# Attention with a tile's output products and gate issued one step later

### What is the reference?

```python
x = x + xattn(layernorm(x), ctx)      # both layers; layer 1 normalises q and k by their RMS
# xattn
q, k, v = h @ Wq, ctx @ Wk, ctx @ Wv  # by head; k and v heads are repeated in groups
attn = softmax(q @ k.T * scale)       # layer 0: with a mask on the context
out = (attn @ v) @ Wo
# the mixture of experts that follows reads layernorm(x) and its gate logits
logits = layernorm(x) @ gate.T
```

### What was edited?

A tile's output products, its result's norm and its gate move one step later on every engine. In step t TensorE now issues the scores of t+1, the result transposes and gate of t-2, the x transposes of t+2, the probability transposes of t, and then the outputs of t-1. VectorE copies the logits of t-2 behind the two passes over the scores of t+1 (`shift`). Tile t's rows of x are loaded a second time, into `res`, for the addition of the residual. Loads and splits of `v` move by a step, and two steps are taken out of the loop at its start and end.

```diff
 def tiles(eng, step):
-    step(0, 0, 0, NT)
-    with eng.Fori(0, B - 1) as b:
+    for t in range(TB + 1):
+        step(t, t % TB, t // TB, NT - t)
+    with eng.Fori(1, B - 1) as b:
...
+        res = sb("res", [P, 2, D])
...
# sync engine
+            def load_residual(t, par):
+                sp.dma_start(res[:, par], x_in[bass.ds(t * P, P), :]).then_inc(s_res[par], 16)
...
+                if not isinstance(t, int) or t > 0:
+                    keep_rows(t - 1)
+                if left >= 2:
+                    load_residual(t + 1, (j + 1) % 2)
...
# tensor engine, step
                     scores(t + 1, jn, bn, 0)
-                prob_transposes(t)
-                if not first:
-                    result_transposes(t - 1)
+                if not first and not second:
+                    result_transposes(t - 2)
                 if left >= 2:
                     scores(t + 1, jn, bn, 1)
-                if not first:
-                    gate_products(t - 1)
+                if not first and not second:
+                    gate_products(t - 2)
                 if left >= 3:
                     transposes(t + 2)
-                outputs(t, j, b)
+                prob_transposes(t)
+                if not first:
+                    outputs(t - 1, (j - 1) % TB, b - (1 if j == 0 else 0))
...
             tiles(pe, step)
-            result_transposes(NT - 1)
-            pe.wait_ge(s_y, NT + 1)
+            result_transposes(NT - 2)
+            gate_products(NT - 2)
+            outputs(NT - 1, TB - 1, B - 1)
+            result_transposes(NT - 1)
             gate_products(NT - 1)
...
# scalar engine
-                split_p(t)
                 if not isinstance(t, int) or t > 0:
-                    result_copy(t - 1)
+                    split_p(t - 1)
+                if not isinstance(t, int) or t > 1:
+                    result_copy(t - 2)
...
             tiles(act, step)
+            result_copy(NT - 2)
+            split_p(NT - 1)
             result_copy(NT - 1)
...
# vector engine
-            def add_output(t, j):
+            def add_output(t, j, b):
                 dve.wait_ge(s_o, t + 2)
                 dve.wait_ge(s_store, 16 * (t + 1))
-                dve.tensor_tensor(y[:], x[:, j, :], o_ps[:], ALU.add).then_inc(s_y, 1)
+                dve.wait_ge(s_res[j % 2], 16 * (2 * b + j // 2 + 1))
+                dve.tensor_tensor(y[:], res[:, j % 2, :], o_ps[:], ALU.add).then_inc(s_y, 1)
...
-                split_p(t)
                 if not isinstance(t, int) or t > 0:
-                    keep_logits(t - 1)
+                    split_p(t - 1)
...
                 if left >= 2:
                     shift(t + 1)
+                if not isinstance(t, int) or t > 1:
+                    keep_logits(t - 2)
...
-                add_output(t, j)
-                result_norm(t)
+                if not isinstance(t, int) or t > 0:
+                    add_output(t - 1, (j - 1) % TB, b - (1 if j == 0 else 0))
+                    result_norm(t - 1)
...
             tiles(dve, step)
+            keep_logits(NT - 2)
+            split_p(NT - 1)
+            add_output(NT - 1, TB - 1, B - 1)
+            result_norm(NT - 1)
             keep_logits(NT - 1)
```

More of the change, by code:

```diff
@@ L512, in attend @@
         s_y = sem("y")
+        s_res = [sem(f"res{i}") for i in range(2)]
         s_store = sem("store")
@@ L550, in _, with keep_rows @@
             sp.sem_inc(s_store, 16)
+            def load_residual(t, par):
+                sp.dma_start(res[:, par], x_in[bass.ds(t * P, P), :]).then_inc(s_res[par], 16)
+            def keep_rows(t):
+                sp.wait_ge(s_y, t + 2)
+                sp.dma_start(x_out[bass.ds(t * P, P), :], y[:]).then_inc(s_store, 16)
+                sp.wait_ge(s_xn2, t + 1)
+                sp.dma_start(xn_out[bass.ds(t * P, P), :], xn2[:]).then_inc(s_keep, 16)
             if mask is not None:
@@ L559, in _ @@
             load_v(0)
+            load_residual(0, 0)
             def step(t, j, b, left):
-                if left >= 4 and not isinstance(t, int):
+                if left >= 4 and (not isinstance(t, int) or t >= 1):
                     sp.dma_start(x[:, (j + 3) % TB], x_in[bass.ds((t + 3) * P, P), :]).then_inc(
@@ L570, in step @@
                     load_a(b + 1)
+                if j == 2 and left >= 3:
                     for half in range(2):
@@ L579, in step @@
                                  ).then_inc(s_zeroed, 16)
[L580 to L583, removed]
+                if not isinstance(t, int) or t > 0:
+                    keep_rows(t - 1)
+                if left >= 2:
+                    load_residual(t + 1, (j + 1) % 2)
             tiles(sp, step)
+            keep_rows(NT - 1)
             sp.wait_ge(s_store, 16 * (NT + 1))
@@ L595, in transposes @@
                 pe.wait_ge(s_xlo, t + 1)
-                if not isinstance(t, int) or t >= 3:
-                    pe.wait_ge(s_xT2, t - 2)
+                if not isinstance(t, int) or t >= 4:
+                    pe.wait_ge(s_xT2, t - 3)
                 for c in range(KC):
@@ L669, in step @@
                 first = isinstance(t, int) and t == 0
+                second = isinstance(t, int) and t == 1
                 if left >= 2:
@@ L673, in step @@
                     scores(t + 1, jn, bn, 0)
+                if not first and not second:
+                    result_transposes(t - 2)
+                if left >= 2:
+                    scores(t + 1, jn, bn, 1)
+                if not first and not second:
+                    gate_products(t - 2)
+                if left >= 3:
+                    transposes(t + 2)
                 prob_transposes(t)
                 if not first:
-                    result_transposes(t - 1)
-                if left >= 2:
-                    scores(t + 1, jn, bn, 1)
-                if not first:
-                    gate_products(t - 1)
-                if left >= 3:
-                    transposes(t + 2)
-                outputs(t, j, b)
+                    outputs(t - 1, (j - 1) % TB, b - (1 if j == 0 else 0))
             pe.wait_ge(s_ident, 16)
@@ L751, in step @@
                         query_squares(t + 1, lambda i: split_a(b + 1, i))
-                    elif j == 0:
+                    elif j == 1:
                         query_squares(t + 1, lambda i: split_v(b, i))
@@ L768, in step @@
                     exps(t + 1)
-                if not normed and j == TB - 1 and left >= 2:
+                if not normed and j == 0 and (not isinstance(t, int) or t > 0):
                     for i in range(PARTS):
-                        split_v(b + 1, i)
+                        split_v(b, i)
             if normed:
@@ L1008, in step @@
                     normalise(t + 1)
-                result_power(t)
-                if left >= 2 and not normed and j == TB - 1:
-                    split_v(b + 1)
+                if not isinstance(t, int) or t > 0:
+                    result_power(t - 1)
+                if not normed and j == 0 and (not isinstance(t, int) or t > 0):
+                    split_v(b)
             pool.memset(power[:], -0.5).then_inc(s_rstd, 1)
@@ L1037, in _ @@
             tiles(pool, step)
+            result_power(NT - 1)
 def route(nc, tag, logits, weight, slot, block_expert, load_weights, split_high, split_low, clear_lap):
```

### What did one profiled run look like?

The page is one execution under the profiler, slowest core; times in us unless marked ns, Lnnn a source line. Parts: engine busy times, 40 slices in busy tenths (PEclk is TensorE's granted clock), DMA queues, the critical chain, the costliest instruction groups (busy, mean ns, idle before and its releaser), DMA issues. The chain is left out here.

```text
span 2093.3 us, 32467 instructions
## 1 busy us (share of the span) xinstructions
PE 1836.7 (88%) x9426; PEld 1567.4 (75%) x9426; DVE 1294.0 (62%) x1896; ACT 848.8 (41%) x1304; POOL 730.3 (35%) x488
## 2 busy tenths in 40 slices
PE   7679999499799998895968999999959889999798
PEld 5457777388688887894646888888748788888798
DVE  2267676533699999453646554555343389999755
ACT  1133322122588887221224232323112178888521
POOL 0033332322355554220006353434242145555322
PEclk9989999699899999997999999999969999999999
DMA  8843451289322321467772313130049812232255
GB/s 287 261 154 144 175 182 64 87 296 321 130 71 70 132 70 65 144 198 277 209 226 81 111 36 111 36 114 25 21 160 315 316 54 70 89 119 74 71 178 174
DMA packets 175678, 299.22 MB, mean 143 GB/s; under 512 B 15234, under 2 KB 67074, under 8 KB 173314
## 3 DMA queue, kind: packets, MB, share of 16 engines
q1 hardware_dynamic: 131458, 248.13, 35.1%
q0 software_dynamic: 10368, 33.56, 5.0%
q10 hardware_dynamic: 33792, 16.78, 2.8%
HBM read 183.86 MB, written 114.56 MB: 143 GB/s over the span
## 5 line engine op out<-in xcount | busy, mean ns | idle before, releaser
L1601 POOL TENSOR_TENSOR m_gu_lo<-m0w_gu,m_gu_hi 128x704 fp32r<-128x704 f32 x80 | 155.1, 1939 | 156.0 <-ACT m_gu_hi L1430 155.9
L1601 POOL TENSOR_TENSOR m_gu_lo<-m1w_gu,m_gu_hi 128x704 fp32r<-128x704 f32 x80 | 154.0, 1925 | 157.5 <-ACT m_gu_hi L1430 157.5
L1430 ACT ACTIVATE m_gu_hi<-m1w_gu 128x704 fp32r (+1 forms) x160 | 126.3, 793 | 31.4 <-PE m1e_gu_ps L99 27.3
L1430 ACT ACTIVATE m_gu_hi<-m0w_gu 128x704 fp32r (+1 forms) x160 | 126.2, 793 | 30.6 <-PE m0e_gu_ps L99 26.1
L1583 POOL DMA_INDIRECT sorted_rows<-m_src,m_slot x64 | 61.9, 968 | 156.6 <-DMA m_src<-xn 133.3
L97 PE MATMUL t_s_ps<-t_a_hi,t_x_hi 128*128 128x512 f32 x256 | 107.5, 420 | 7.5 <-DVE t_z L846 5.4
L1503 DVE TENSOR_TENSOR m_gu_lo<-m0w_gu,m_gu_hi 128x704 fp32r<-128x704 f32 x80 | 106.8, 1335 | 6.9 <-ACT m_gu_hi L1430 6.8
L1503 DVE TENSOR_TENSOR m_gu_lo<-m1w_gu,m_gu_hi 128x704 fp32r<-128x704 f32 x80 | 106.0, 1326 | 7.9 <-ACT m_gu_hi L1430 7.9
L97 PE MATMUL t_q_ps<-t_wq_hi,t_x_hi 128*128 128x512 f32 x256 | 102.7, 401 | 5.8 <-ACT t_qsq L713 4.1
L97 PE MATMUL t_o_ps<-t_v_hi,t_p_hi 128*128 128x512 f32 x256 | 105.3, 411 | 2.3 <-DVE logits L877 1.9
L97 PE MATMUL m1e_gu_ps<-m_gu_hi,m1e_xT 128*128 128x352 f32 x312 | 105.1, 337 | 0.6 <-DVE m_gu_lo L1503 0.6
(11 more groups left out here) (350 smaller groups left out, 5325.0 us busy)
## 6 DMA issues: line engine op xcount, KB each, us to landing
expert_rows<-m_y SPq DMA_DIRECT2D x78, 256.0 KB, 2.0
v<-p_v_st SPq DMA_DIRECT2D x64, 256.0 KB, 4.1
a<-p_a_st ACTq DMA_DIRECT2D x64, 256.0 KB, 5.6
a_raw<-a SPq DMA_DIRECT2D x32, 512.0 KB, 6.4
v_raw<-v SPq DMA_DIRECT2D x32, 512.0 KB, 8.9
m_src<-xn SPq DMA_DIRECT2D x64, 256.0 KB, 4.6
m_res<-x SPq DMA_DIRECT2D x64, 256.0 KB, 6.2
m0w_gu<-in_gu SPq DMA_DIRECT2D x9, 1408.0 KB, 7.9
```

The lines of the kernel that those rows point to most:

```text
L1430: act.activation(gu_hi[:, c], gu_raw(e, c), ACT.Copy).then_inc(s_guhi, 1)
L1601: pool.tensor_tensor(gu_lo[:, c], gu_raw(e, c), gu_hi[:, c].bitcast(F32), ALU.subtract).then_inc(s_gulo[1], 1)
```

### How long did it take before?

| | before |
|---|---|
| time, median of 3 runs | 2094.68 us (2091.42 to 2096.96) |
| span of the profiled execution | 2093.3 us |
| mean granted TensorE clock | 0.951 of full speed |
| TensorE busy (PE) | 1836.7 us, 88% |
| VectorE busy (DVE) | 1294.0 us, 62% |
| ScalarE busy (ACT) | 848.8 us, 41% |
| GpSimd busy (POOL) | 730.3 us, 35% |

### What did the forecast say?

The prediction took TensorE to set the pace inside the attention. Its terms, -13 for removed waits, +14 for logits waits and +16 for ends and starts, summed to +17 us, so 2111 us, range 2097 to 2121.

### Faster or slower?

Slower: a run takes 2.3% more time than it did.

The change made the kernel slower: 2142.65 us (median of 4 runs, 2132.47 to 2147.90) against 2093.05 us before (4 runs, 2088.99 to 2096.96). The ratio is 1.0227, with a 95% interval of 1.0189 to 1.0265. The profiled execution has a span of 2142.4 us at a mean granted clock of 0.941.

What follows compares the result with a forecast made beforehand.

Steps and rivals of the forecast that it cites:

- TensorE sets the pace and layer 1 has no wait to give back: Attention: TensorE sets the pace; in layer 1 it is busy for all of a 50 us stretch, no wait to remove.
- -13: Layer 0: about 10 us of waits of the normalised result's transposes should go, and 1 to 3 us of smaller ones.
- +14: Steps of both layers: output products wait 0.5 us for the logits' copy, some 14 times in each layer, 14 us.
- +16: Both layers: 12 us more at each end, 4 us less at each start, 8 us net per layer, 16 in all.
- the second load of the residual rows: Residual addition: the extra load is small and lands a step ahead of its use; no time was given for it.
- +17: Whole kernel: the sum of -13, +14 and +16, in us, so about 2111 us.

### Why was the prediction right about the direction and wrong about the size?

The kernel went from 2093.05 to 2142.65 us. The main cause is the end of each layer, the stretch from the last scores to the last gate product: issuing a tile's outputs one step later leaves one more tile's products, and the whole chain of its norm, behind the last scores, where nothing else fills TensorE. The ends grew from 27.3 to 47.4 us in layer 0 and from 28.9 to 46.4 in layer 1, 37.6 in all. With this late end alone put into the old kernel it took 2128.34 us against 2091.98. In the new kernel with only another order behind the last scores (the products of the last two tiles ahead of the gate of the tile before) it took 2116.30, and the ends were 25.2 us shorter. So about 25 of the 37.6 us come from that order, and the other 12.4 are about one more run of products, 5.9 us, in each layer. The second cause is the copy of the logits behind the two passes over the scores; moved ahead of them, the new kernel took 2120.39 us. With both edits it took 2096.00.

Below, the middle of a layer is the stretch from the scores of tile 2 (in layer 1 its query products) to the end of the last scores, and its first step the same stretch for tile 1 alone.

- **The prediction said TensorE sets the pace and layer 1 has no wait to give back.** That was right: layer 1's middle could only lose, and it went from 347.1 to 356.5 us. Of its new waits, 7.3 us were for the logits; another 2.6 us, which the prediction did not list, were three waits of the scores for the split of `a` on GpSimd.

- **It said 13 us of waits would go in layer 0, because the transposes of the normalised result run a step later (-13). This step failed.** The products and the norm moved by the same step, so the transposes got no more time. They got less: in a plain step TensorE reached them 4.1 us after the end of that tile's products before the change, and 3.2 to 3.3 us after it, since the transposes of the probabilities, 1.1 us, no longer stand between. Without the logits, TensorE's waits in layer 0's middle were 9.8 us before (7.4 for the normalised result, 2.4 for the probabilities) and 8.8 after (3.5 and 5.3). The wait for the normalised result moved from the last tile of a batch to the second. The 5.3 us are new: the low split of the probabilities now stands behind the splits of `v` on VectorE at each batch change, and the transposes into that single buffer wait up to 2.50 us for it. With the copy of the logits put first, the wait for the normalised result was again 7.3 us. In no run of the new order did these waits of the middle fall by more than 1.0 us. The term was also read too large: of the 11.5 us of waits between 130 and 400 us, 4.1 lay behind the last scores, 3.1 of them at the last tile, so 7.4 and not 10 were there to go in the steps.

- **It said the logits would add 0.5 us in a step, 14 in all (+14).** The mechanism was right, the size low: 18.4 us in 26 waits, and 22.3 us of time came back when the copy was put first. The estimate took every step as a plain one. Plain steps did wait 0.4 to 0.7 us; in layer 0 the wait was 1.0 us in each step in which VectorE splits `a` ahead of the passes, and up to 1.6 us at batch changes, where VectorE was late. Of the time that came back, 18.0 us lay in the middles and 4.1 in the ends.

- **It said the ends would add 12 us each, less 4 at each start (+16). Mis-sized: this is the largest miss.** The first steps saved 3.2 and 3.6 us, near the forecast. The ends added 20.1 and 17.5 instead of 12. The prediction put one more run of products and one more chain there; but in the old order a single run of 5.9 us and the last softmax had overlapped, and in the new one the products of each of the last two tiles, 14 and 15, wait for the norm, transposes, copy and gate of the tile before, because TensorE's list has that gate first and its logits share one PSUM tile with the outputs. In layer 1's end that made 5.4 us more idle and 12.1 us more busy. The busy part also holds a lower clock: the granted clock of that stretch fell from 0.85 to 0.78, and the products of the last two tiles took 7.3 and 8.0 us where a run at full clock takes 5.9. When the products of 14 no longer waited for the gate of 13, the clock was 0.94 and the end 12.8 us shorter.

- **It said the second load of the residual rows would not matter.** That held. VectorE's addition of the residual waited 27 times in the trace, each time for the products and never for the load (the view of waits, kernel after):

```profile
DVE t_y L887 <- PE t_o_ps L99: 85.3, 27, 9.0
```

With the load still in place, and the first four steps of the loop still written out ahead of it as the diff has them, both edits together came within 4 us of the old kernel, so neither of these holds the loss.

In sum, +17 was forecast as -13 + 14 + 16. By the traces the ends and starts make 37.6 - 6.8 = 30.8, and the middles of the layers 19.5, which hold 16.5 us of waits for the logits and no net gain.

### What carries over to other kernels?

A step of delay in a software pipeline is paid at the end of every loop: list what is left behind the last iteration, one engine at a time, with every shared buffer, before counting what the delay hides in the middle. Where two producers take turns in one buffer, a late copy on a third engine stops the next producer; put the small copy ahead of the long passes. Moving a result and its consumer by the same step gives the consumer no more time; compare the distance between the two, not their places. Where the middle is already busy for all of its time, a deeper pipeline has only waits at irregular places to remove, and may move them rather than remove them.

### What did the runs show of the hardware?

At a batch change of layer 0, VectorE's two subtractions that split `v` took 6.72 us beside the same work on GpSimd (5.72 us). The timeline of the kernel after, with what followed:

```profile
273.93 5.72 POOL L1021 TENSOR_TENSOR t_v_lo<-v_raw,t_v_hi 128x1024 fp32r<-128x1024 f32 x2 [0.41 <-ACT t_v_hi L747]
274.02 6.72 DVE L860 TENSOR_TENSOR t_v_lo<-v_raw,t_v_hi 128x1024 fp32r<-128x1024 f32 x2
...
280.67 1.21 DVE L881 TENSOR_TENSOR t_p_lo<-t_pt_ps,t_p_hi 128x1024 fp32r<-128x1024 f32 x1
...
282.03 1.06 PE L651 MATMUL t_pt_ps<-all_ident,t_p 128*128 128x128 f32 x8 [2.50 <-DVE t_p_lo L881]
```

Over the whole trace of that kernel (ns: least, median, most):

```profile
L1021 POOL TENSOR_TENSOR t_v_lo<-v_raw,t_v_hi x16: 2377/2407/3352, 118.0 to 1496.1; 128x1024 fp32r<-128x1024 f32 x16
L860 DVE TENSOR_TENSOR t_v_lo<-v_raw,t_v_hi x16: 1214/1226/3441, 120.6 to 1490.4; 128x1024 fp32r<-128x1024 f32 x16
```

One such subtraction on VectorE mostly takes 1.2 us, and up to 3.4 beside GpSimd. The Trainium skill, "SBUF — State Buffer", section SBUF: two separate sides, says that VectorE with two SBUF inputs and GpSimd, where it reads SBUF, take a shared pair of ports in turn, the later one waiting for the whole instruction. The trace agrees: the most, 3.44 us, is about one subtraction of its own and one of GpSimd (2.4 us in the median). Here that delay stood ahead of a split that TensorE waited for.

TensorE's clock fell in the ends of the layers: after 3.12 us without work and the small transposes and gate around it, a run of output products starts with matmuls of 0.63 us and ends with matmuls of 0.40. Two windows of the last run in layer 1's end, kernel after, have the granted clock at 0.50 and then at 1.00:

```profile
1558.30:1562.50 4.20, 4.20 (x10) 3.37 (x11) 0.00 (x0) 0.00 (x0) 0.00 (x0) 0.50 0.00 0
1563.20:1565.90 2.70, 2.70 (x13) 2.19 (x12) 0.00 (x0) 0.00 (x0) 0.00 (x0) 1.00 0.00 0
```

The Trainium skill, "TensorE: Matmul & The Clock Gate", section What's actually happening, says that the clock has two levels, 1.2 and 2.4 GHz, chosen by how busy the engine has lately been. The trace agrees: the two windows stand at 0.50 and 1.00 of full speed, and the granted mean was 0.78 over the whole end and 1.00 in the middle of the layer. So a wait in an end can cost more than its own length: the two late runs of products took 7.3 and 8.0 us instead of 5.9.
